# Third threshold with its sign turned: differences on GpSimd, side by exclusive or, one list of eight; embedding of three images at once

**Trace summary.** One profiled execution on the slowest core, in us unless ns is written; L12 is line 12 of the kernel. 1 busy time (PEld: TensorE's weight loads), 2 busy tenths in 40 slices (PEclk: granted clock), 3 DMA queues, 4 the chain that ended last, 5 costly groups with the idle time before them and its releaser, 6 DMA issues.

```text
span 3360.9 us, 82985 instructions
## 1 busy us (share of the span) xinstructions
PE 2740.0 (82%) x22281; PEld 2098.7 (62%) x22281; DVE 2809.3 (84%) x11013; ACT 2785.1 (83%) x12673; POOL 2167.3 (64%) x3409
## 2 busy tenths in 40 slices
PE   4688888888888888888888888988888888647776
PEld 3466666666666666666666666666666666436665
DVE  1899999999999999999999999999999999822222
ACT  3999999999999999999999999999999999611111
POOL 3456767667676667767766676776676766444554
PEclk7899999999999998999999999999999999868888
DMA  1001100000000000000000000000000000016776
GB/s 51 11 14 20 20 21 21 21 21 20 14 20 20 21 21 21 21 15 19 20 20 21 21 21 21 18 17 20 20 21 21 21 20 17 11 38 158 174 176 139
DMA packets 181453, 116.34 MB, mean 35 GB/s; under 512 B 100208, under 2 KB 172484, under 8 KB 180964
## 3 DMA queue, kind: packets, MB, share of 16 engines
q1 hardware_dynamic: 146596, 91.60, 10.0%
q0 software_dynamic: 34368, 19.34, 3.9%
HBM read 66.51 MB, written 33.40 MB: 30 GB/s over the span
## 4 chain that ended last, share of the span: by engine, by line
DVE 38%; ACT 27%; PE 13%; issue 12%; DMA 4%; POOL 3%; DVEq 1%; SPq 1%; POOLq 0%; ACTq 0%
ACT JK L831 14%; DVE PR L1175 6%; DVE S L1028 5%; DVE ML L1070 5%; DVE MU L1047 4%; ACT E L819 4%; DVE XU L1037 4%; ACT SIDE L850 4%; DMA E<-x_rows,ids_t 2%; DMA out<-E,ids_t 2%; PE bank L1521 2%; DVE XL L1057 2%; PE bank L1676 1%; DVE RD L1180 1%; ACT PTT L861 1%
## 5 line engine op out<-in xcount | busy, mean ns | idle before, releaser
L831 ACT ACTIVATE JK<-S,thr 128x165 f32<-128x165 f32 x2688 | 1124.0, 442 | 3.4 <-POOL thr L562 1.7
L607 POOL DMA_INDIRECT slot_token<-TOKI,SLOT x512 | 541.3, 1057 | 202.8 <-issue 182.6
L850 ACT ACTIVATE SIDE<-S,t 128x165 f32<-128x165 f32 x1344 | 572.4, 447 | 9.4 <-POOL t L574 4.4
L831 ACT ACTIVATION_READ_ACCUMULATOR JK<-S,thr 128x1 f32 x2688 | 565.0, 210 | 0.0
L819 ACT ACTIVATE E<-bank,nb 128x165 f32<-128x165 f32 x1344 | 523.8, 418 | 14.6 <-DVE S L1028 14.4
L1175 DVE SCALAR_TENSOR_TENSOR PR<-S,TV,E 128x165 f32<-128x165 f32 x1344 | 434.1, 379 | 0.0
L1028 DVE TENSOR_SCALAR_CACHE_REDUCE S<-bank 128x165 f32<-128x165 f32 x1344 | 357.9, 314 | 12.5 <-PE bank L1504 10.5
L1047 DVE MAX8 MU<-XU 128x8 f32<-128x165 f32 x1344 | 349.2, 311 | 0.2 <-DVE XU L1037 0.2
L1070 DVE MAX8 ML<-XL 128x8 f32<-128x165 f32 x1344 | 339.7, 307 | 0.7 <-POOL XL L589 0.7
L1037 DVE SCALAR_TENSOR_TENSOR XU<-SIDE,S 128x495 f32<-128x495 f32 x448 | 317.0, 708 | 11.9 <-ACT SIDE L850 11.4
L589 POOL TENSOR_TENSOR XL<-SIDE,S 128x495 f32<-128x495 f32 x256 | 308.0, 1203 | 28.9 <-ACT SIDE L850 14.3
(11 more groups left out here) (196 smaller groups left out, 6981.8 us busy)
## 6 DMA issues: line engine op xcount, KB each, us to landing
S<-in_w_gate SPq DMA_DIRECT2D x64, 192.0 KB, 2.7
S<-in_w_up SPq DMA_DIRECT2D x64, 192.0 KB, 3.3
S<-in_w_down SPq DMA_DIRECT2D x64, 192.0 KB, 3.4
x_rows<-X SPq DMA_DIRECT2D x64, 160.0 KB
H<-in_txt SPq DMA_DIRECT2D x64, 128.0 KB, 5.9
QA<-QT SPq DMA_DIRECT2D x512, 10.3 KB
QB<-QT SPq DMA_DIRECT2D x512, 10.3 KB
out<-OT SPq DMA_DIRECT2D x64, 128.0 KB
```

Of the source, the lines that this page charges most:

```text
L607: pool.indirect_dma_start(slot_token, bass.IndirectOffsetOnAxis(SLOT[r % 2][:, 0, k:k + 1], 0), TOKI[r % 2][:, :], None, bounds_check=SLOT ...
L831: act.activation(JK[:, t % 4, :], S[r % 2][:, t, :], ACT.Sign, bias=(t0, t1)[n][:, t:t + 1], scale=-1.0, accum_out=(c0, c1)[n][:, t:t + 1] ...
L850: act.activation(SIDE[:, t % GROUP + GROUP * (g % 2), :], S[r % 2][:, t, :], ACT.Sign, bias=t2[r % 2][:, t:t + 1], scale=-1.0, accum_out=c ...
```

**Starting point.**

| what | value |
|---|---|
| median of three runs | 3372.02 us |
| the profiled execution's own time | 3362.61 us |
| its span | 3360.9 us |
| busy share of the span: PE, DVE, ACT, POOL | 82%, 84%, 83%, 64% |
| chain that ended last, by engine | DVE 38%, ACT 27%, PE 13%, issue 12% |
| POOL XL (L589), four groups of three tiles an image | 1203 ns each |
| DVE EQ (L1076), four A (L1082 to L1090), two reductions (L1096, L1098), an image, from 1000 to 2290 us | 533, 328, 327, 323, 321, 488, 488 ns |
| DVE embedding steps L982, L986, L991, L995, once an image, same stretch | 417, 412, 165, 408 ns |
| POOL embedding steps L504, L509, L512, once an image, same stretch | 571, 1597, 721 ns |

**Reference program.**

```python
h = layernorm(concat([cls, patches @ W_tok + b_tok]) + pos) * gamma + beta      # 37 rows for each of 64 images
h = concatenate([h, txt], axis=1)                                               # T = 37 + 128 = 165 rows, D = 256
scores = einsum("bhid,bhjd->bhij", q, k) * scale                                # 16 heads: 2640 rows of 165 per image
topk_scores, indices = top_k(scores, 49)                                        # int(165 * 0.3) = 49
masked = full_like(scores, -inf); masked[indices] = topk_scores
h = h + (softmax(masked) @ v) @ W_out.T + b_out
h = h + shared_mlp(layernorm(h)) + routed_experts(layernorm(h))                 # 64 experts, top 8, capacity 128
```

**Change tried.** The third threshold is kept as `nt`, its negative. GpSimd forms X = (S + nt) * 2^-40 for all 21 tiles, into a ring of five buffers of three tiles. The count of the third threshold is taken from X: by Sign on ScalarE for groups 0 to 2, by a comparison with an accumulated sum on VectorE for groups 3 to 6. From the count VectorE works out, in 3 + 3 + 3 small steps, on which side of the threshold the wanted value lies, turns the bits of X by exclusive or with plus or minus 1.9999999, and takes one list of eight by MAX8 instead of two. The choice of the value and the test whether a row is sure are rewritten for one list. The embedding of the 36 patches is done for three images at once (111 partitions) instead of for each image (37), and a transfer brings each image's rows to where they are used. The orders in which the engines issue an iteration are rearranged; GpSimd begins an iteration with four groups of `apart` and does the other three after the slot tokens, and VectorE puts slices of the mask between the small steps at its end.

```diff
...
 NG = NT // GROUP
 AHEAD = 4 * GROUP
...
+FLIP = 2.0 - 2.0 ** -23
+DOWN = 2.0 ** -40
+LEAST = 2.0 ** -90
+TINY = 2.0 ** -120
...
-        t2 = [sb(f"t2{n}", [P, NT]) for n in range(2)]
+        nt = [sb(f"nt{n}", [P, NT]) for n in range(2)]
...
+        s_cnt, CN = sem("s_cnt"), 2 * NT
+        s_c2 = sem("s_c2")
+        THIRD = [3, 4, 5, 6]
+        BY_ACT = [g for g in range(NG) if g not in THIRD]
+        s_cd, CD = sem("s_cd"), GROUP * len(THIRD)
+        C2 = NT - CD
+        SETS = [(0, 1, 2), (3, 4), (5, 6)]
...
+                pool.tensor_tensor(u2[:, lo:hi], u1[:, lo:hi], u0[:, lo:hi], ALU.subtract).then_inc(s_up, 1)
                 pool.wait_ge(s_up, UP * i + 16 + 3 * half)
-                pool.tensor_tensor(t2[r % 2][:, lo:hi], t0[:, lo:hi], u2[:, lo:hi], ALU.mult).then_inc(s_up, 1)
+                pool.tensor_tensor(nt[r % 2][:, lo:hi], t0[:, lo:hi], u2[:, lo:hi], ALU.mult).then_inc(s_up, 1)
...
-            def under(i, r, g):
-                pool.wait_ge(s_cnt, CN * i + 2 * NT + GROUP * (g + 1))
-                if NT * i + GROUP * (g - 2) > 0:
-                    pool.wait_ge(s_ml, NT * i + GROUP * (g - 2))
-                at = GROUP * (g % 2)
-                pool.tensor_tensor(XL[g % 3][:, :, :], SIDE[:, at:at + GROUP, :], S[r % 2][:, GROUP * g:GROUP * (g + 1), :],
-                                   ALU.mult).then_inc(s_xp, 1)
+            def apart(i, r, g):
+                n = NG * i + g
+                pool.wait_ge(s_up, UP * i + (17 if g < AHEAD // GROUP else 20))
+                if n >= DEEP:
+                    pool.wait_ge(s_list, GROUP * (n - DEEP + 1))
+                for t in range(GROUP * g, GROUP * (g + 1)):
+                    last = pool.tensor_scalar(X[n % DEEP][:, t % GROUP, :], S[r % 2][:, t, :], nt[r % 2][:, t:t + 1], DOWN,
+                                              ALU.add, ALU.mult)
+                last.then_inc(s_xp, 1)
...
+            def third_count(i, g):
+                if g == BY_ACT[0]:
+                    ahead(act, s_turn, TN * (i - 1) + 2 * len(SETS), i - 1)
+                act.wait_ge(s_xp, NG * i + g + 1)
+                for k in range(GROUP):
+                    t = GROUP * g + k
+                    n = GROUP * share(i, BY_ACT, g) + k
+                    if n >= 3:
+                        act.wait_ge(s_c2, n - 2)
+                    act.activation(JL[:, n % 3, :], X[(NG * i + g) % DEEP][:, k, :], ACT.Sign, bias=tiny[:, :], scale=-1.0,
+                                   accum_out=c2[:, t:t + 1]).then_inc(s_c2, 1)
...
+            def front_embed(n):
+                dve.wait_ge(s_gp, n + 1)
+                if n:
+                    dve.wait_ge(s_gg, 4 * n)
+                dve.tensor_tensor(TK[:, :], bF[0:TRIO, 0:D], POSB[:, :], ALU.add).then_inc(s_gd, 1)
...
+            def third_count(i, g):
+                if g == THIRD[0]:
+                    ahead(dve, s_turn, TN * (i - 1) + 2 * len(SETS), i - 1)
+                dve.wait_ge(s_xp, NG * i + g + 1)
+                for k in range(GROUP):
+                    t = GROUP * g + k
+                    n = GROUP * share(i, THIRD, g) + k
+                    if n >= 3:
+                        dve.wait_ge(s_cd, n - 2)
+                    dve.tensor_scalar(JD[:, n % 3, :], X[(NG * i + g) % DEEP][:, k, :], 0.0, None, ALU.is_lt, ALU.add,
+                                      accum_out=c2[:, t:t + 1]).then_inc(s_cd, 1)
+            def span(k):
+                return GROUP * SETS[k][0], GROUP * SETS[k][-1] + GROUP
+            def side(i, k):
+                lo, hi = span(k)
+                if SETS[k][0] in THIRD:
+                    dve.wait_ge(s_cd, GROUP * share(i, THIRD, SETS[k][-1] + 1))
+                    scale, base = -8.0, -4.0 * (MIDDLE - T)
+                else:
+                    dve.wait_ge(s_c2, GROUP * share(i, BY_ACT, SETS[k][-1] + 1))
+                    scale, base = -4.0, -4.0 * MIDDLE
+                if k == 0:
+                    ahead(dve, s_turn, TN * i, i - 1)
+                gated()
+                dve.tensor_scalar(off[:, lo:hi], c2[:, lo:hi], scale, base, ALU.mult, ALU.add).then_inc(s_turn, 1)
+            def side2(i, k):
+                lo, hi = span(k)
+                dve.wait_ge(s_turn, TN * i + 2 * k + 1)
+                if k == 0:
+                    ahead(dve, s_sel, SEL * (i - 1) + 4, i - 1)
+                dve.tensor_scalar(flip[:, lo:hi], off[:, lo:hi], FLIP, -FLIP, ALU.min, ALU.max).then_inc(s_turn, 1)
+            def sides(i):
+                dve.wait_ge(s_turn, TN * i + 2 * len(SETS))
+                ahead(dve, s_sel, SEL * (i - 1) + 7, i - 1)
+                dve.tensor_scalar(turn[:, :], off[:, :], 1.0, -1.0, ALU.min, ALU.max).then_inc(s_turn, 1)
+            def places(i):
+                dve.wait_ge(s_turn, TN * i + 2 * len(SETS) + 1)
+                ahead(dve, s_sel, SEL * (i - 1) + 11, i - 1)
+                dve.tensor_tensor(ab[:, 0, :], off[:, :], turn[:, :], ALU.mult).then_inc(s_turn, 1)
+            def places2(i):
+                dve.wait_ge(s_turn, TN * i + 2 * len(SETS) + 2)
+                dve.scalar_tensor_tensor(ab[:, 1, :], turn[:, :], 8.0, ab[:, 0, :], ALU.mult, ALU.add).then_inc(s_turn, 1)
+            def one_side(i, g):
+                n = NG * i + g
+                dve.wait_ge(s_turn, TN * i + 2 * [g in v for v in SETS].index(True) + 2)
+                at = flip[:, GROUP * g:GROUP * g + GROUP].rearrange("p (n a) -> p n a", a=1).to_broadcast([P, GROUP, T])
+                bits = X[n % DEEP][:, :, :].bitcast(i32)
+                dve.tensor_tensor(bits, bits, at.bitcast(i32), ALU.bitwise_xor).then_inc(s_x, 1)
+            def nearest(i, g):
+                n = NG * i + g
+                dve.wait_ge(s_x, n + 1)
                 if g == 0:
-                    ahead(dve, s_sel, SEL * (i - 1) + 4, i - 1)
+                    ahead(dve, s_sel, SEL * (i - 1) + 10, i - 1)
                 gated()
                 for t in range(GROUP * g, GROUP * (g + 1)):
-                    dve.max(MU[:, t, :], XU[g % 2][:, t % GROUP, :]).then_inc(s_mu, 1)
...
             def rank(i):
-                signs = c2[:, :].rearrange("p (n a) -> p n a", a=1).to_broadcast([P, NT, SPAN])
-                dve.wait_ge(s_cnt, CN * (i + 1))
-                dve.tensor_tensor(EQ[:, :, :], signs, RANK[:, :, :].to_broadcast([P, NT, SPAN]), ALU.is_ge).then_inc(s_sel, 1)
+                dve.wait_ge(s_turn, TN * (i + 1))
+                dve.tensor_tensor(GH[:, :, :].rearrange("p c (n k) -> p (c n) k", k=WIN),
+                                  ab[:, :, :].rearrange("p c (n a) -> p (c n) a", a=1).to_broadcast([P, 2 * NT, WIN]),
+                                  INDEX[:, :, :].to_broadcast([P, 2 * NT, WIN]), ALU.is_lt).then_inc(s_sel, 1)
             def candidates(i):
-                dve.wait_ge(s_mu, NT * (i + 1))
+                dve.wait_ge(s_list, NT * (i + 1))
                 dve.wait_ge(s_sel, SEL * i + 1)
-                dve.tensor_tensor(A1[:, :, 0:WIN], EQ[:, :, 0:WIN], MU[:, :, :], ALU.mult).then_inc(s_sel, 1)
-                dve.tensor_tensor(A2[:, :, 0:WIN], EQ[:, :, 1:WIN + 1], MU[:, :, :], ALU.mult).then_inc(s_sel, 1)
...
             def threshold(i):
-                dve.wait_ge(s_sel, SEL * i + 5)
-                dve.tensor_reduce(TV[:, :], A1[:, :, :], AX.X, ALU.min).then_inc(s_sel, 1)
+                dve.wait_ge(s_sel, SEL * i + 2)
+                dve.tensor_reduce(LV[:, :, :], GL[:, :, :].rearrange("p c (n k) -> p c n k", k=WIN), AX.X, ALU.min).then_inc(s_sel, 1)
+            def threshold2(i):
+                dve.wait_ge(s_sel, SEL * i + 3)
+                dve.tensor_tensor(EV[:, :].bitcast(i32), LV[:, 0, :].bitcast(i32), flip[:, :].bitcast(i32), ALU.bitwise_xor).then_inc(s_sel, 1)
+            def threshold3(i, r):
+                dve.wait_ge(s_sel, SEL * i + 4)
+                dve.scalar_tensor_tensor(TV[:, :], EV[:, :], 1.0 / DOWN, nt[r % 2][:, :], ALU.mult, ALU.subtract).then_inc(s_sel, 1)
...
+            def exact(i):
+                dve.wait_ge(s_sel, SEL * i + 8)
+                dve.scalar_tensor_tensor(SP[:, :], EA[:, :], LEAST, HL[:, :], ALU.max, ALU.is_le).then_inc(s_sel, 1)
+            def small(i):
                 dve.wait_ge(s_sel, SEL * i + 6)
-                dve.tensor_reduce(NV[:, :], A2[:, :, :], AX.X, ALU.min).then_inc(s_sel, 1)
...
+            def within(i):
                 dve.wait_ge(s_sel, SEL * i + 10)
-                dve.scalar_tensor_tensor(OK[:, :], NV[:, :], 0.0, GD[:, :], ALU.is_lt, ALU.mult).then_inc(s_sel, 1)
+                dve.scalar_tensor_tensor(OK[:, :], ab[:, 0, :], float(8 * WIN - 11), GD[:, :], ALU.is_lt, ALU.mult).then_inc(s_sel, 1)
...
+            def front_embed(n):
+                pe.wait_ge(s_patch[n % 2], 16 * sum(len(of_trio(m)) for m in range(n % 2, n + 1, 2)))
+                if n == 1:
+                    pe.wait_ge(s_gd, 1)
+                elif n:
+                    pe.wait_ge(s_fa, FA * (PACKED * n - PACKED))
```

(130 more changed lines are left out.)

542 lines of the change are left out of this document (213 added, 329 removed).

**Outcome.** The kernel now needs 6.3% less time.

The changed kernel takes 3156.36 us (median of four runs, 3149.43 to 3171.55) beside 3370.91 us of the kernel before (3366.91 to 3374.13): a ratio of 0.937, with a 95% interval of 0.9335 to 0.9406. The profiled execution took 3171.55 us, the longest of the four.

What follows compares the result with a forecast made beforehand. The prediction took ScalarE and VectorE together to bound the images' stage. VectorE's 4.1 us shed, less a quarter taken back, gave 3.0 us an iteration, 64 times, 190 us of 3372: 3185 us expected, between 3110 and 3300.

Steps and rivals of the forecast that it cites:

- no single engine bounds the stage of the images: Images' stage: ScalarE and VectorE, busy 95% each, fill about 42.3 of 44.5 us an iteration; both must get shorter.
- VectorE sheds 4.1 us an iteration: VectorE, images' stage: 13.4 us of list and masked-copy work removed, less added counts, exclusive ors and small steps: 4.1 us net.
- the prices taken: VectorE's added work: twelve counting passes at 314 ns plus 74 ns of read, seven exclusive ors at XL's price, 4.6 us.
- The thirteen more small steps: VectorE, each iteration: some thirteen added small steps at 171 ns, costing 2.2 us.
- ScalarE sheds 5.4 us: ScalarE, each iteration: twelve of 21 third passes given away at 447 ns each, 5.4 us less.
- GpSimd rises from 31 to 35 us: GpSimd, each iteration: 21 differences add 10.8 us, less 4.8 of XL and 1.9 of embedding; about 35 us busy.
- GpSimd and the chained small steps take back a quarter of what VectorE sheds: Images' stage: a quarter of the 4.1 us is lost again, leaving 3.0 us an iteration.
- The way to the other side: GpSimd's differences slowed to 1.0 us each set an iteration of about 46 us, 3470 us; chance of slower 0.10.
- The embedding of three images at once: Shared embedding: TensorE loses two thirds of its embedding matmuls, GpSimd sheds 1.9 us, VectorE saves 0.9 us.
- The sum: Images' stage: 3.0 us an iteration, 64 times, 190 us of 3372 gained; experts' stage untouched.

**Why the prediction was right, and where its account was off.**

Forecast were 3185 us (3110 to 3300); measured were 3156.36. The main cause of the gain is that ScalarE and VectorE, both busy 95% of the images' stage, got shorter together: ScalarE gave twelve of its 21 third passes an image to VectorE, which had room for them because it takes one list of eight from each row instead of two. Two runs show that VectorE's relief doesn't earn this alone. With two thirds of one list left out of the kernel before, VectorE fell from 948 to 883 us busy in 1000 and the time by only 24 us, 3367.43 to 3343.13. With the twelve counts put back on ScalarE in the kernel after, VectorE was busy only 76%, and the time went from 3156.36 to 3559.33 us; ScalarE's work alone filled 43.1 us an iteration there, where a whole iteration had taken 41.55, while the rest of that loss is in part the order of the passes and TensorE's clock. That ScalarE's relief alone would earn little in the kernel before was not tried, nor was the new order of issue without the new work.

- That no single engine bounds the stage of the images, as ScalarE and VectorE were both busy 95%: right as far as the two runs reach; lightening VectorE alone earned 0.4 us an iteration.
- VectorE sheds 4.1 us an iteration: right, by two misses that cancel. Busy time per iteration is share times length, 0.948 x 44.48 = 42.2 us before and 0.913 x 41.55 = 37.9 us after, 4.2 us less. Counting at 312 ns and exclusive or at 663 ns stand within 1% of the prices taken. The thirteen more small steps were priced at 171 ns, 2.2 us in all; by the means of their records they cost 2.8 us (two of them, the clamping of the side to plus or minus 1.9999999, took 337 ns each). A bonus of 0.65 us came unasked: two normalizing passes fell from 771 and 693 ns to 417 and 399, as GpSimd's masked copies beside them were gone (the last section has the records).
- ScalarE sheds 5.4 us: 4.3 us measured (0.949 x 44.48 to 0.911 x 41.55). The 447 ns are the length of one record, and records overlap; in the timeline Sign passes start 0.42 us apart, and twelve of those are 5.0 us. So the term was mis-sized by 1.1 us; the remaining 0.7 us of it was not traced.
- GpSimd rises from 31 to 35 us: this step missed. It stayed at 30.9 us (0.744 x 41.55). The difference was priced at 512 ns, the mean of the key centring (an instruction of GpSimd of the same kind and size), but that mean held disturbed records: its median was 408 ns with a longest of 725, and the long ones lie beside VectorE instructions that read two SBUF tiles, which none of the differences has beside it. The differences themselves ran at 404 ns in the median, 8.5 us an image instead of 10.8. Beyond the four masked copies (XL) that is 3.7 us more. The embedding gave back 2.2 us of it instead of 1.9, as its multiplication took 1.6 us for each image and now takes 0.74 us for three; the other 1.5 us are spread over GpSimd's small steps and slot stores.
- GpSimd and the chained small steps take back a quarter of what VectorE sheds: the amount was about right, some 4.2 us shed by each of the two engines and 2.9 us won in the profiled executions (3.35 us by the medians of the times), but the place was not shown to be this, so the fit is in part luck. ScalarE now stands still 2.35 us an iteration for the first scores of the next image, 0.12 us before, as its iteration no longer opens with a pass over the image before; its wait for TensorE's transposes fell from 1.06 to 0.06 us in exchange. VectorE reaches those scores late in part because of a register load and a branch. Taking both away earned 39 us (32 by the ratios) of the 83 us in question (4.2 less 2.9 us, 64 times; 54 us by the medians), and ScalarE still stood still 1.8 us an iteration. The rest went into waits for the embedding's transfer and for TensorE. What finally closes the iteration is several waits of one to three microseconds on four engines, and which is first was not settled.
- The way to the other side, differences slowed by VectorE to 1 us each, so that GpSimd sets the iteration at 3470 us: the slowing didn't come (511 ns was the longest of 504), but that GpSimd's work can set the iteration is real and was underrated. With every difference formed twice, 0.86 us for both, the kernel took 3618.31 us.
- The embedding of three images at once: named, but its relief of TensorE stood in the sum at nothing. With its load spread over all iterations as before, the kernel took 3187.64 us, so about 31 us of the gain (35 by the ratios) are its share on TensorE. The load put back in one lump every third iteration cost 130 us, four times as much.
- The sum: 3.0 us an iteration or 190 us were forecast, 2.93 us were measured between the profiled executions (3362.61 and 3171.55 us) and 215 us between the medians. That it came so close is in part luck: TensorE's share was left out of it, and the part taken back was reasoned from a GpSimd 4 us busier than it became.

**What to carry to other kernels.**

When two engines are both busy 95% of a stage, price a change by what it takes off each of them; what comes off one alone is mostly lost, here 3.2 us an iteration for a gain of 0.4. A share of 74% is no licence for more work on an engine whose results open the iteration for the others: 9.8 us more on it cost 7.2. Take the price of an instruction from its undisturbed records, not from a mean that holds collisions, and see what will run beside it in the new order. And ask what an engine does first in an iteration, for a pass over older data there hides the hand-over of the new.

**What the runs showed of the hardware.**

The granted clock follows TensorE's idle time here. In the kernel with all third counts on ScalarE, PE did nothing from 1502 to 1504 us, the granted clock fell from 1.00 to 0.50 (2.4 to 1.2 GHz), and it was back at 1.00 after 1512 us, with PE busy again from about 1505; the mean over the stretch fell from 0.97 to 0.91. A delay that ScalarE caused so made TensorE's next matmuls slower. The Trainium skill, TensorE: Matmul & The Clock Gate, section "What's actually happening", has these two levels and ties them to how busy the engine has been; the trace agrees.

What an instruction of GpSimd costs went by what VectorE did beside it. The source view, 1000 to 2000 us, of the key centring in the kernel before and of the differences in the kernel after (ns: shortest, median, longest), and two key centrings beside VectorE's masks in the timeline:

```profile
L536 POOL TENSOR_SCALAR KZ<-KT,ks x46: 404/408/725, 1006.7 to 1999.4; 128x165 f32<-128x165 f32 x46
```

```profile
L643 POOL TENSOR_SCALAR X<-S,nt x504: 397/404/511, 1009.1 to 1982.4; 128x165 f32<-128x165 f32 x168
```

```profile
1053.74 1.19 POOL L536 TENSOR_SCALAR KZ<-KT,ks 128x165 f32<-128x165 f32 x2 [0.21 <-POOL ks L532]
1054.07 1.34 DVE L1175 SCALAR_TENSOR_TENSOR PR<-S,TV,E 128x165 f32<-128x165 f32 x4
```

Of the 46 key centrings 34 overlap in time with a VectorE instruction that reads two SBUF tiles, such as the mask: 404 to 725 ns, 555 in the median. The other twelve took 404 to 408. None of the 504 differences overlaps with such an instruction. The other way round, GpSimd's masked copies of the kernel before, which read two SBUF tiles, ran from 1049 to 2307 ns, and VectorE's normalizing pass over 37 rows took 1312 to 1320 ns in the nine of 28 records that overlap with one, and 395 to 399 ns in the 19 that don't (1000 to 2290 us). All 28 passes over 128 rows overlap with one: 923 ns in the median. The Trainium skill, SBUF — State Buffer, section "Who interferes with whom", says that VectorE and GpSimd share a pair of ports, that a VectorE instruction with two SBUF inputs contends with a GpSimd instruction that reads SBUF, and that a `tensor_scalar` which also writes its accumulator does not. The key centrings agree with the second of these. The counts that moved to VectorE are of the last kind, and the traces are in line with it: the differences that ran beside them took 402 to 408 ns. No run here varies this alone.

Between VectorE's last mask and its next instruction 1.63 us passed for a register load from SBUF and a branch around a long body that was not entered. The source views of the kernel after, 1000 to 2000 us, on VectorE's queue:

```profile
L1222 DVEq TENSOR_LOAD <-flag x24: 305/830/2072, 1008.2 to 1965.3; - x24
...
L1223 DVEq COMPARE_BRANCH  x24: 56/67/72, 1008.6 to 1965.7; - x24
```

The load's record has 0.83 us in the median, the branch's own 0.07 us. Which of the two causes the rest of the stillness was not tried.
